# Four-block network on one core: tile 0's attention weights left unnormalised, their sums on GpSimd, other banks and another order

## The chip, the core and the metric

The kernel runs on one core of one Trainium2 chip. A core has TensorE (PE in the rows; PEld is its weight load), VectorE (DVE), ScalarE (ACT), GpSimd (POOL) and SyncE (SP), which run in program order and wait for each other by semaphores. The metric is the device time of one execution in microseconds; smaller is better. All arithmetic is fp32; a matmul shows as two records in the trace.

## What is computed

The input is `x[8, 32, 24, 24]`. Four blocks follow each other: a convolutional attention over 3x3 neighbours, a mixture of experts, a second convolutional block and a feed-forward block, each with a normalisation ahead and a residual. The change is in the first one:

```python
t = jnp.einsum('bchw,oc->bohw', x, W_trans)
q, k, v = jnp.split(t, 3, axis=1)
kn = _neighbors3x3(k)
vn = _neighbors3x3(v)
att = jnp.einsum('bgdhw,bgdnhw->bgnhw', q, kn) / math.sqrt(d)
att = jax.nn.softmax(att, axis=2)
out = jnp.einsum('bgnhw,bgdnhw->bgdhw', att, vn)
...
x = x + _L0_conv_ref(_ln_c(x), L0_conv_W_trans)
```

There are 4 heads of 8 channels; the softmax runs over the 9 neighbours `n`. The second block's normalisation needs the centred `x` and its variance over channels.

## The kernel before

The 8 images are two tiles of 4 images x 32 channels = 128 partitions, with 576 pixels each. A tile's 288-column halves are called g = 0 and 1, its 144-column quarters q = 0 to 3. PSUM has eight banks: `AB` are banks 0 and 1 for tile 0 and 2 and 3 for tile 1, `CD` are 4 and 5, 6 and 7. The program of each engine is written out by hand, in one order for each engine, and semaphores carry the dependences.

- **Front.** `centre`, `variance`, `inverse_std` and `widen` normalise x, `scale` writes `y`, and `qkv_half` multiplies a half by the weights for Q, K or V. TensorE does K and Q of tile 0, V of tile 0, Q and K of tile 1, V of tile 1 (L711 to L727). ScalarE copies Q to `q_sb` (`q_copy`) and V into the padded `vpad`; K goes to `kpad`.
- **Products and head sums.** For each neighbour n, Q times the shifted K: n = 0 to 5 on VectorE (`product`, L1177), 6 to 8 on GpSimd (L424). `head_sum` (L532) adds the 8 channels of a head, in four products for the four quarters, into three banks of three neighbours each.
- **Softmax.** VectorE takes the maximum over banks (L1310, L1312) and subtracts it (L1319), ScalarE takes Exp in three groups of three neighbours (L1057) into `att`, TensorE adds the nine through an identity product (L753), ScalarE takes Ln and Exp of it (L1060, L1062), VectorE multiplies (L1323) into `attn`.
- **Value loop.** `spread(u)` (L555), u = 0 to 5, takes one tile and three neighbours and repeats each head's weight over its 8 channels: four products with 32 rows each, quarter q into bank 4 + q. `terms(u)` (L1188) multiplies the four by the shifted V. A pair of banks is written again once VectorE has read it, so spreads are split in pairs. GpSimd adds three terms (`gsum`, L434, L437), TensorE centres the sums and adds them in `AB` (`add_centred`, L541), on top of the centred x. `keep_clock` (L476) and `keep_clock_beside` (L482) are products of zeros that keep TensorE running.
- **After the loop.** `squares`, `variance(1, t)`, `widen(1, t)` and `scale(1, t)` normalise for the experts' `gate(t)` (L563), then `logits`, `selection` and the blocks behind. `x1_raw` on GpSimd (L443 to L448) adds the uncentred x for a later residual.

```python
def add_centred(t, term, first=False, last=False, halves=(0, 1)):
    for g in halves:
        done = nc.tensor.matmul(PS[:, AB[t][g], 0:HS], con("cen"), term[:, g * HS:(g + 1) * HS],
                                start=first, stop=last, skip_group_check=True)
```

## Time and profile before

| | us |
|---|---|
| median of 3 runs | 123.57 (123.12 to 123.68) |
| the profiled execution | 123.24 |
| its span, first to last instruction | 121.4 |
| PE busy | 109.6 (90%) |
| DVE busy | 66.2 (55%) |
| POOL busy | 46.7 (38%) |
| ACT busy | 43.5 (36%) |
| chain that ended last, by engine | PE 83%, ACT 6%, DVE 5%, issue 3% |

Busy time is the time in which an engine's instructions lie; a busy PE is not PE at its peak, since records of pipelined matmuls overlap. The chain is the work that ended last, followed back from the last instruction: at each step to what released it, or to the instruction before it on its engine. The mean granted clock of TensorE is 0.997 of 2.4 GHz.

### The profile page before, as it was taken

The page shows a single profiled execution, that of the slowest core. Times are in us where ns is not written, and L with a number is a line of the kernel's source. Part 1 is how long each engine was busy: PE and PEld are TensorE (multiplying, and loading weights), DVE is VectorE, ACT ScalarE, POOL GpSimd, SP SyncE. Part 2 cuts the span into 40 slices and gives each one's busy share as a digit, 9 for nine tenths or more (in the row PEclk, how much of TensorE's full clock was granted, in tenths as well). Part 3 has the DMA queues.
Part 4 walks back from the last instruction along what each step waited for, and adds up shares of the span by engine and source line. Part 5 has one row for each costly group of instructions (what it writes and reads, how often), then busy time and mean ns, then how long its engine had stood idle before and what let it go on. Part 6 is the DMA issues. An engine that isn't in the chain of part 4 may idle for free.

```text
span 121.4 us, 2253 instructions
## 1 busy us (share of the span) xinstructions
PE 109.6 (90%) x819; PEld 74.7 (62%) x819; DVE 66.2 (55%) x151; ACT 43.5 (36%) x107; POOL 46.7 (38%) x37
## 2 busy tenths in 40 slices
PE   5889969968989999999999999899999999999850
PEld 4456649664524456557887867584896687644520
DVE  0154998645986791376640431692661185534880
ACT  2454260052000042286473007226215526452914
POOL 8799987000299689999700000000000000044000
PEclk9999999999999999999999999999999999999998
DMA  3997000000000000000000000000000000010005
GB/s 97 338 364 102 0 0 5 5 0 0 0 3 0 0 0 5 0 0 3 0 0 0 0 5 0 0 0 0 5 0 0 0 0 0 16 17 3 0 5 197
DMA packets 3683, 3.55 MB, mean 29 GB/s; under 512 B 2006, under 2 KB 3030, under 8 KB 3672
## 3 DMA queue, kind: packets, MB, share of 16 engines
q1 hardware_dynamic: 3240, 2.90, 8.3%
q10 hardware_dynamic: 432, 0.51, 1.5%
q8 instruction: 7, 0.11, 0.4%
q14 instruction: 4, 0.03, 0.1%
HBM read 2.81 MB, written 0.59 MB: 28 GB/s over the span
## 4 chain that ended last, share of the span: by engine, by line
PE 83%; ACT 6%; DVE 5%; issue 3%; ACTq 1%; DVEq 0%
PE PS L476 9%; PE PS L541 8%; PE PS L555 6%; PE PS L673 6%; PE PS L516 5%; PE PS L510 4%; PE PS L532 4%; PE PS L649 4%; PE PS L659 4%; PE PS L683 3%; PE PS L490 3%; PE PS L909 2%; PE PS L590 2%; PE PS L753 2%; PE PS L581 2%
## 5 line engine op out<-in xcount | busy, mean ns | idle before, releaser
L459 POOL TENSOR_TENSOR y<-h,x 128x576 f32<-128x576 f32 x2 | 2.8, 1400 | 49.2 <-DVE h L1160 49.2
L476 PE MATMUL PS<-spin 128*128 128x288 f32 x40 | 14.4, 476 | 1.3 <-DVE spin L1289 1.2
L1188 DVE TENSOR_TENSOR prods<-PS,vpad 128x432 f32<-128x432 f32 x24 | 13.1, 601 | 2.7 <-PE PS L555 2.3
L434 POOL TENSOR_TENSOR prods<-prods 128x576 f32<-128x576 f32 x6 | 8.4, 1406 | 13.3 <-DVE prods L1188 13.3
L961 ACT ACTIVATE sq<-PS 128x288 f32<-128x288 f32 x12 | 4.9, 412 | 23.0 <-PE PS L541 18.7
L541 PE MATMUL PS<-prods,cst 128*128 128x288 f32 x36 | 10.6, 426 | 0.0
L476 PEld LDWEIGHTS PS<-spin 128*128 128x128 f32 x40 | 7.5, 210 | 4.2 <-DVE spin L1289 1.2
L555 PE MATMUL PS<-attn,wpk 32*128 32x432 f32 x48 | 9.0, 572 | 0.9 <-DVE prods L1188 0.4
L541 PEld LDWEIGHTS PS<-prods,cst 128*128 128x128 f32 x36 | 6.3, 189 | 4.7 <-issue 3.4
L1177 DVE TENSOR_TENSOR prods<-PS,kpad 128x576 f32<-128x576 f32 x12 | 8.2, 750 | 0.6 <-ACT q_sb L1035 0.6
L1153 DVE COPY xc<-PS 128x288 f32<-128x288 f32 x10 | 4.5, 458 | 7.1 <-ACT sq L961 6.8
L424 POOL TENSOR_TENSOR prods<-q_sb,kpad 128x576 f32<-128x576 f32 x6 | 7.7, 1320 | 0.4 <-ACT q_sb L1035 0.3
L516 PE MATMUL PS<-y,qkv_bd 128*128 128x288 f32 x24 | 6.7, 421 | 1.3 <-ACT kpad L1049 0.9
L1255 DVE TENSOR_TENSOR gram<-PS,wpk 117x234 f32<-117x234 f32 x10 | 3.9, 399 | 6.3 <-PE PS L673 6.3
L673 PE MATMUL PS<-U,xT 65*117 65x181 f32 x40 | 7.1, 324 | 0.1
L510 PE MATMUL PS<-rstd,cst 64*128 64x144 f32 x64 | 6.1, 309 | 0.9 <-ACT rstd L977 0.9
L510 PEld LDWEIGHTS PS<-rstd,cst 64*128 64x128 f32 x64 | 4.4, 186 | 3.7 <-issue 1.8
L673 PEld LDWEIGHTS PS<-U,xT 65*117 65x117 f32 x40 | 6.0, 180 | 0.7 <-issue 0.6
L516 PEld LDWEIGHTS PS<-y,qkv_bd 128*128 128x128 f32 x24 | 4.2, 189 | 3.3 <-issue 2.0
L446 POOL TENSOR_TENSOR x<-x,prods 128x576 f32<-128x576 f32 x4 | 6.0, 1502 | 0.3
L555 PEld LDWEIGHTS PS<-attn,wpk 32*128 32x128 f32 x48 | 3.0, 182 | 4.6 <-DVE prods L1188 1.9
L437 POOL TENSOR_TENSOR prods<-prods 128x576 f32<-128x576 f32 x4 | 5.6, 1404 | 0.3
(136 smaller groups left out, 201.2 us busy)
## 6 DMA issues: line engine op xcount, KB each, us to landing
wpk<-in_pack SPq DMA_DIRECT2D x1, 849.0 KB, 6.1
ew<-in_experts SPq DMA_DIRECT2D x2, 256.0 KB, 7.0
U<-in_values SPq DMA_DIRECT2D x2, 162.5 KB
x_in<-in_x SPq DMA_DIRECT2D x2, 144.0 KB, 2.8
x_in<-in_x ACTq DMA_DIRECT2D x1, 288.0 KB, 4.8
result<-y SPq DMA_DIRECT2D x1, 288.0 KB, 2.1
qkv_bd<-in_qkv SPq DMA_DIRECT2D x1, 192.0 KB, 4.4
result<-y SPq DMA_DIRECT2D x1, 192.0 KB, 2.1
```

The lines of the kernel that those rows point to most:

```text
L424: nc.gpsimd.tensor_tensor(prods[:, t, n, :].rearrange("p (r c) -> p r c", c=WW), q_sb[:, t, :].rearrange("p (r c) -> p r c", c=WW), kpad[: ...
L434: nc.gpsimd.tensor_tensor(total, a, prods[:, t, m * TRI + 1, :], ALU.add).then_inc(gsum_rdy[t], 1)
L437: nc.gpsimd.tensor_tensor(a, a, prods[:, t, m * TRI + 2, :], ALU.add).then_inc(gsum_rdy[t], 1)
L446: nc.gpsimd.tensor_tensor(xs[1][:, t, :], xs[1][:, t, :], term, ALU.add).then_inc(x1_sum[t], 1)
L476: nc.tensor.matmul(PS[:, bank, 0:HS], spin[:, 0:P], spin[:, :], start=True, stop=True)
L510: last = nc.tensor.matmul(PS[:, AB[t][g], par * QS:(par + 1) * QS], sel[64 * g:64 * g + 64, par, :], rstd[64 * g:64 * g + 64, t, :], start ...
L516: nc.tensor.matmul(PS[:, bank, 0:HS], qkv_bd[:, w, :], cut(y, t)[:, g, :], start=True, stop=True).then_inc(signal, 1)
L541: done = nc.tensor.matmul(PS[:, AB[t][g], 0:HS], con("cen"), term[:, g * HS:(g + 1) * HS], start=first, stop=last, skip_group_check=True)
L555: nc.tensor.matmul(PS[:, 4 + q, 0:TRI * QS], heads[32 * q:32 * q + 32, t, :], attn[32 * q:32 * q + 32, m * TRI:(m + 1) * TRI, :].rearrange ...
L673: last = nc.tensor.matmul(PS[0:GW, BK[t][GRAM_BANK[k]], i * (GW + V2):(i + 1) * (GW + V2)], xT[:, t, g * GW:(g + 1) * GW], U[:, t, g, :], ...
L1177: nc.vector.tensor_tensor(prods[:, t, n, :].rearrange("p (g r c) -> p g r c", g=2, c=WW), rows24(both(AB[t])), k, ALU.mult).then_inc(prod_ ...
L1188: nc.vector.tensor_tensor(prods[:, t, m * TRI:(m + 1) * TRI, q * QS:(q + 1) * QS].rearrange("p n (r c) -> p n r c", c=WW), PS[:, 4 + q, 0: ...
```

## The change

- **Front.** TensorE widens tile 1's statistics ahead of Q(0), and does K and Q of tile 1 ahead of V(0); V(1) moves behind all head sums, into banks 7 and 0. The copy of K(0) and the first product of tile 0 are done in halves. Head sums are in another order, and the maximum is first taken of bank 4, then of banks 5 and 6.
- **Softmax.** The nine identity products are gone. GpSimd adds `att` in two 128x432 and two 128x144 additions into `wsum`. Tile 0's weights stay unnormalised: `spread` takes `att` for t = 0 and `attn` for t = 1. `attn` is written behind terms(2).
- **Tile 0's sum.** TensorE adds the terms uncentred in `AB[0]` (`add_weighted`): products 0, 1 and 2 one by one, the sums of 3 to 5 and 6 to 8 from GpSimd. The reciprocal of the weight sums is spread over channels (`spread_inverse`, banks 6 and 2), copied by ScalarE to `rw`, and VectorE multiplies the sum by it into `sr` (`scaled_sum`). TensorE centres `sr` (`centre_scaled`), VectorE adds the centred x kept in `xc` (`join`), and ScalarE squares from `xc` instead of PSUM. `x1_raw(0)` is one addition of x and `sr`.
- **Spreads** always go in fours, over banks given by `SPREAD_BANK`; spread(u) for u from 2 on waits for two terms of the spread before, spread(1) for one of them. Two scaled sums, two joins and the pairs of terms interleave on VectorE.
- **Tile 1** is centred term by term as before but without x, which `join(1, 1)` adds; its last halves come in another order around `variance(1, 0)` and `widen(1, 0)`.

```diff
+        SPREAD_BANK = ((2, 3, 7, 0), (4, 5, 6, 2), (7, 3, 4, 5), (2, 3, 6, 7), (4, 5, 2, 3), (6, 7, 4, 5))
+        INV_BANK = (6, 2)
         OUT_AT, TURN_AT = 2 * ER, 4 * ER
-        VBANK, TOKEN_BANK, SCORE_BANK = (7, 6), 4, (4, 6, 5)
+        VBANK, MAB_BANK, TOKEN_BANK, SCORE_BANK = (7, 6, 7, 0), 1, 4, (4, 6, 5)
...
+            pool.wait_ge(sexp_rdy, 2)
+            nc.gpsimd.tensor_tensor(wsum[:, :, :], att[:, 0:TRI, :], att[:, TRI:2 * TRI, :], ALU.add).then_inc(ssum_rdy, 1)
+            pool.wait_ge(sexp_rdy, 3)
+            pool.wait_ge(ssum_rdy, 1)
+            nc.gpsimd.tensor_tensor(wsum[:, :, :], wsum[:, :, :], att[:, 2 * TRI:NBR, :], ALU.add).then_inc(ssum_rdy, 1)
+            for i in (1, 2):
+                pool.wait_ge(ssum_rdy, i + 1)
+                nc.gpsimd.tensor_tensor(wsum[:, 0, :], wsum[:, 0, :], wsum[:, i, :], ALU.add).then_inc(ssum_rdy, 1)
...
+                if t == 0:
+                    pool.wait_ge(sr_rdy, 2)
+                    nc.gpsimd.tensor_tensor(xs[1][:, 0, :], x_in[:, 0, :], sr[:, :], ALU.add).then_inc(x1_rdy[0], 1)
+                    return
...
+            def spread_inverse():
+
+                pe.wait_ge(term_rdy, 4 * 2)
+                pe.wait_ge(srec_rdy, 2)
+                for i, q in enumerate((0, 2, 1, 3)):
+                    if i == 2:
+                        pe.wait_ge(inv_done, 2)
+                    nc.tensor.matmul(PS[:, INV_BANK[q // 2], (q % 2) * QS:(q % 2 + 1) * QS], heads[32 * q:32 * q + 32, 0, :],
+                                     srec[32 * q:32 * q + 32, :], start=True, stop=True).then_inc(inv_done, 1)
+
+            def add_weighted(n, first=False, last=False):
+
+                pe.wait_ge(term_rdy, 4 * (n // TRI + 1))
+                for g in range(2):
+                    done = nc.tensor.matmul(PS[:, AB[0][g], 0:HS], idn, prods[:, 0, n, g * HS:(g + 1) * HS],
+                                            start=first, stop=last, skip_group_check=True)
+                    if last:
+                        done.then_inc(sum_done, 1)
+
+            def centre_scaled():
+
+                for g in range(2):
+                    pe.wait_ge(sr_rdy, g + 1)
+                    nc.tensor.matmul(PS[:, AB[0][g], 0:HS], con("cen"), sr[:, g * HS:(g + 1) * HS],
+                                     start=True, stop=True).then_inc(xc_done[0], 1)
+
+            def spread(u):
 
                 t, m = divmod(u, TRI)
                 if t == 0:
+                    pe.wait_ge(sexp_rdy, m + 1)
+                else:
                     pe.wait_ge(attn_rdy, m + 1)
-                for pair in pairs:
-                    if u >= 1:
-                        pe.wait_ge(term_rdy, 4 * (u - 1) + 2 * pair + 2)
-                    for q in (2 * pair, 2 * pair + 1):
-                        nc.tensor.matmul(PS[:, 4 + q, 0:TRI * QS], heads[32 * q:32 * q + 32, t, :],
-                                         attn[32 * q:32 * q + 32, m * TRI:(m + 1) * TRI, :].rearrange("k n s -> k (n s)"),
-                                         start=True, stop=True).then_inc(spread_done, 1)
+                if u == 0:
+                    pe.wait_ge(v_rdy, 2 * T)
+                elif u == 1:
+                    pe.wait_ge(sdiff_rdy, TRI)
+                    pe.wait_ge(term_rdy, 1)
+                else:
+                    pe.wait_ge(term_rdy, 4 * (u - 1) + 2)
+                if u == 3:
+                    pe.wait_ge(srec_rdy, 4)
+                weights = (att, attn)[t]
+                for q in range(4):
+                    nc.tensor.matmul(PS[:, SPREAD_BANK[u][q], 0:TRI * QS], heads[32 * q:32 * q + 32, t, :],
+                                     weights[32 * q:32 * q + 32, m * TRI:(m + 1) * TRI, :].rearrange("k n s -> k (n s)"),
+                                     start=True, stop=True).then_inc(spread_done, 1)
...
-                last = nc.tensor.matmul(PS[:, VBANK[0], 0:QS], idn, att[:, n, :], start=(n == 0), stop=(n == NBR - 1))
             spread(2)
+            spread_inverse()
+            add_weighted(1)
...
-            act.wait_ge(ssum_done, 1)
-            nc.scalar.activation(lsum[:, :], PS[:, VBANK[0], 0:QS], ACT.Ln).then_inc(lsum_rdy, 1)
-            act.wait_ge(lsum_rdy, 1)
+            act.wait_ge(ssum_rdy, 4)
+            nc.scalar.activation(lsum[:, :], wsum[:, 0, :], ACT.Ln).then_inc(srec_rdy, 1)
+            act.wait_ge(srec_rdy, 1)
             nc.scalar.activation(srec[:, :], lsum[:, :], ACT.Exp, scale=-1.0).then_inc(srec_rdy, 1)
-            squares_keep(1, 0)
+            for g in range(2):
+                act.wait_ge(inv_done, g + 3)
+                nc.scalar.copy(rw[:, g * HS:(g + 1) * HS], PS[:, INV_BANK[g], 0:HS]).then_inc(srec_rdy, 1)
+
+            squares(1, 0, 0)
+            squares(1, 0, 1)
...
+            for g in range(2):
+                dve.wait_ge(k_done[0], g + 1)
+                nc.vector.tensor_copy(inner(kpad, 0)[:, g, :, :], rows24(both(CD[0]))[:, g, :, :]).then_inc(k_rdy[0], 1)
             scale(0, 1)
+            dve.wait_ge(k_rdy[0], 2)
+            for g in range(2):
+                dve.wait_ge(q_rdy[0], g + 1)
+                first_product(g)
...
-            dve.wait_ge(score_rdy, 2)
-            nc.vector.tensor_reduce(smax2[:, 0, :], PS[:, 4:6, 0:TRI * QS].rearrange("p b (m s) -> p s b m", s=QS), AX.XY, ALU.max)
+            dve.wait_ge(score_rdy, 1)
+            nc.vector.tensor_reduce(smax2[:, 0, :], PS[:, 4, 0:TRI * QS].rearrange("p (m s) -> p s m", s=QS), AX.X, ALU.max)
             dve.wait_ge(score_rdy, 3)
-            nc.vector.tensor_reduce(smax2[:, 1, :], PS[:, 6, 0:TRI * QS].rearrange("p (m s) -> p s m", s=QS), AX.X,
+            nc.vector.tensor_reduce(smax2[:, 1, :], PS[:, 5:7, 0:TRI * QS].rearrange("p b (m s) -> p s b m", s=QS), AX.XY,
                                     ALU.max).then_inc(smax_rdy, 1)
...
+            def scaled_sum(g):
+
+                dve.wait_ge(sum_done, g + 1)
+                dve.wait_ge(srec_rdy, 4)
+                nc.vector.tensor_tensor(sr[:, g * HS:(g + 1) * HS], PS[:, AB[0][g], 0:HS], rw[:, g * HS:(g + 1) * HS],
+                                        ALU.mult).then_inc(sr_rdy, 1)
+
             dve.wait_ge(v_rdy, 4)
-            for u in range(5):
-                terms(u)
-            terms(5)
+            terms(0)
+            terms(1)
+            terms(2)
+            dve.wait_ge(srec_rdy, 2)
+            for m in range(TRI):
+                normalised(m)
+            terms(3)
+            terms(4, (0, 1))
+            scaled_sum(0)
+            scaled_sum(1)
+            terms(4, (2, 3))
+            terms(5, (0, 1))
+            join(1, 0)
+            terms(5, (2, 3))
             scale(1, 0)
-            keep(1, 1, 0)
-            keep(1, 1, 1)
+            join(1, 1)
             selection(0)
             scale(1, 1)
```

TensorE at the front, from the first products with the weights (`qkv_bd`) to the first head sums (`32x144`), before; `PS<-rstd` is the widening:

```order
L516 MATMUL PS<-y,qkv_bd 128x288 [waits y_rdy0,qkv_ld]
L516 MATMUL PS<-y,qkv_bd 128x288 [waits y_rdy0] x3
L510 MATMUL PS<-rstd,cst 128x144 [waits xc_kept1,rstd_rdy1]
L510 MATMUL PS<-rstd,cst 128x144 x3
L516 MATMUL PS<-y,qkv_bd 128x288 [waits y_rdy0] x2
L516 MATMUL PS<-y,qkv_bd 128x288 [waits y_rdy1] x2
L516 MATMUL PS<-y,qkv_bd 128x288 [waits y_rdy1,v_rdy]
L516 MATMUL PS<-y,qkv_bd 128x288 [waits y_rdy1]
L516 MATMUL PS<-y,qkv_bd 128x288 [waits k_rdy1,y_rdy1,k_rdy0,pack_ld]
L516 MATMUL PS<-y,qkv_bd 128x288 [waits y_rdy1]
L532 MATMUL PS<-prods,wpk 32x144 [waits prod_rdy0]
```

The same place of the changed kernel:

```order
L539 MATMUL PS<-y,qkv_bd 128x288 [waits y_rdy0,qkv_ld]
L539 MATMUL PS<-y,qkv_bd 128x288 [waits y_rdy0]
L533 MATMUL PS<-rstd,cst 128x144 [waits xc_kept1,rstd_rdy1]
L533 MATMUL PS<-rstd,cst 128x144 x3
L539 MATMUL PS<-y,qkv_bd 128x288 [waits y_rdy0] x2
L539 MATMUL PS<-y,qkv_bd 128x288 [waits y_rdy1] x4
L539 MATMUL PS<-y,qkv_bd 128x288 [waits k_rdy1,y_rdy0,k_rdy0,pack_ld]
L539 MATMUL PS<-y,qkv_bd 128x288 [waits y_rdy0]
L557 MATMUL PS<-prods,wpk 32x144 [waits prod_rdy0]
```

The widening moved ahead of Q(0), four halves of K(1) and Q(1) ahead of V(0), and V(1) is no longer here.

TensorE between the last head sum and the third spread, before (`att,wpk` are the nine identity products, `attn,wpk` the spreads, `spin` the clock keepers):

```order
L541 MATMUL PS<-x_in,cst 128x288 x2
L476 MATMUL PS<-spin 128x288 [waits mab_rdy]
L753 MATMUL PS<-att,wpk 128x144 [waits sexp_rdy] x9
L541 MATMUL PS<-x_in,cst 128x288 x2
L555 MATMUL PS<-attn,wpk 128x432 [waits attn_rdy]
L555 MATMUL PS<-attn,wpk 128x432 x3
L482 MATMUL PS<-spin 128x224 x3
L555 MATMUL PS<-attn,wpk 128x432 [waits term_rdy,attn_rdy]
L555 MATMUL PS<-attn,wpk 128x432
L482 MATMUL PS<-spin 128x224
L555 MATMUL PS<-attn,wpk 128x432 [waits term_rdy,attn_rdy]
```

The same place of the changed kernel, up to the inverse spread (L578); L585 is `add_weighted`, L615 `spread`:

```order
L794 MATMUL PS<-wpk 65x65
L499 MATMUL PS<-spin 128x288 x2
L615 MATMUL PS<-att,wpk 128x432 [waits v_rdy,sexp_rdy]
L615 MATMUL PS<-att,wpk 128x432 x3
L499 MATMUL PS<-spin 128x288 [waits mab_rdy]
L615 MATMUL PS<-att,wpk 128x432 [waits term_rdy,sdiff_rdy,sexp_rdy]
L615 MATMUL PS<-att,wpk 128x432 x3
L499 MATMUL PS<-spin 128x288
L585 MATMUL PS<-prods,wpk 128x288 [waits term_rdy]
L585 MATMUL PS<-prods,wpk 128x288
L615 MATMUL PS<-att,wpk 128x432 [waits term_rdy,sexp_rdy]
L578 MATMUL PS<-srec,wpk 128x144 [waits srec_rdy,term_rdy]
```

The spreads now wait for Exp (`sexp_rdy`) and not for normalised weights (`attn_rdy`).

VectorE in the value loop, before (`prods<-PS,vpad` are the terms):

```order
L1319 TENSOR_TENSOR att<-PS,smax 128x432 x2
L1323 TENSOR_TENSOR attn<-att,srec 128x432 [waits srec_rdy]
L1323 TENSOR_TENSOR attn<-att,srec 128x432 x2
L1188 TENSOR_TENSOR prods<-PS,vpad 128x3x144 [waits spread_done,v_rdy]
L1188 TENSOR_TENSOR prods<-PS,vpad 128x3x144 [waits spread_done] x23
L1160 TENSOR_TENSOR y<-PS,xc 128x288 [waits wide_done0,xc_kept0] x2
```

The same place of the changed kernel:

```order
L1365 TENSOR_TENSOR att<-PS,smax 128x432 x2
L1232 TENSOR_TENSOR prods<-PS,vpad 128x3x144 [waits spread_done,v_rdy]
L1232 TENSOR_TENSOR prods<-PS,vpad 128x3x144 [waits spread_done] x11
L1370 TENSOR_TENSOR attn<-att,srec 128x432 [waits srec_rdy]
L1370 TENSOR_TENSOR attn<-att,srec 128x432 x2
L1232 TENSOR_TENSOR prods<-PS,vpad 128x3x144 [waits spread_done] x6
L1377 TENSOR_TENSOR sr<-PS,rw 128x288 [waits srec_rdy,sum_done] x2
L1232 TENSOR_TENSOR prods<-PS,vpad 128x3x144 [waits spread_done] x4
L1270 TENSOR_TENSOR xc<-PS,xc 128x288 [waits xc_done0] x2
L1232 TENSOR_TENSOR prods<-PS,vpad 128x3x144 [waits spread_done] x2
L1197 TENSOR_TENSOR y<-PS,xc 128x288 [waits wide_done0,xc_kept0] x2
```

The normalising products stand in the middle of the terms, and the scaled sums and joins between the later ones.

## Rows read from the trace of the kernel before

**Rows 1.** Chain of waits in order of time, front: start us, us, what.

```profile
9.27 2.18 PE PS L516 x8
11.45 0.70 PE PS L510 x8
...
18.72 3.37 PE PS L532 x104
...
22.11 1.06 DVE smax L1310
23.16 0.53 DVE smax L1312
```

**Rows 2.** The same chain through the softmax.

```profile
24.06 0.62 DVE att L1319
...
24.70 0.57 ACT att L1057
...
25.32 2.49 PE PS L753 x18
...
28.15 0.33 ACT srec L1062
...
29.17 1.01 PE PS L555 x8
```

**Rows 3.** The same chain in the value loop and up to the first gate.

```profile
30.18 1.33 PE PS L482 x6
...
36.23 1.17 PE PS L541 x4
37.40 1.03 PE PS L555 x8
...
39.60 0.92 PE PS L555 x4
...
45.98 0.38 PE PS L500 x8
...
49.47 0.70 PE PS L510 x8
...
51.34 0.69 PE PS L563 x4
...
52.06 0.49 ACT logit L984
```

**Rows 4.** Timeline: start us, us, engine, line, operation, out<-in, count [idle before <-releaser].

```profile
11.07 0.81 ACT L1035 COPY q_sb<-PS 128x288 f32<-128x288 f32 x2 [1.37 <-PE PS L516]
13.39 4.79 DVE L1177 TENSOR_TENSOR prods<-PS,kpad 128x576 f32<-128x576 f32 x7
16.73 3.88 POOL L424 TENSOR_TENSOR prods<-q_sb,kpad 128x576 f32<-128x576 f32 x3 [0.34 <-ACT q_sb L1035]
28.50 1.65 DVE L1323 TENSOR_TENSOR attn<-att,srec 128x432 f32<-128x432 f32 x3 [2.81 <-ACT srec L1062]
30.26 2.87 DVE L1188 TENSOR_TENSOR prods<-PS,vpad 128x432 f32<-128x432 f32 x5
```

**Rows 5.** Timeline of GpSimd and VectorE, additions alone and beside each other.

```profile
33.98 1.40 POOL L437 TENSOR_TENSOR prods<-prods 128x576 f32<-128x576 f32 x1
55.34 1.80 POOL L446 TENSOR_TENSOR x<-x,prods 128x576 f32<-128x576 f32 x1
55.06 0.82 DVE L1203 SCALAR_TENSOR_TENSOR pick<-rest,prob 64x576 f32<-64x576 f32 x1 [0.28 <-ACT prob L989]
61.17 0.74 DVE L1203 SCALAR_TENSOR_TENSOR pick<-rest,prob 64x576 f32<-64x576 f32 x1
```

**Rows 6.** Groups by line: count | busy us, mean ns of one | idle before.

```profile
L1188 DVE TENSOR_TENSOR prods<-PS,vpad 128x432 f32<-128x432 f32 x24 | 13.1, 601 | 2.7 <-PE PS L555 2.3
L1160 DVE TENSOR_TENSOR y<-PS,xc 128x288 f32<-128x288 f32 x8 | 3.3, 447 | 4.3 <-PE PS L510 4.3
```

**Rows 7.** Windows: us, busy us of PE, PEld, DVE, ACT, POOL, then PEclk, DMA.

```profile
15.00:17.40 2.40, 1.46 (x6) 0.68 (x4) 2.40 (x4) 1.58 (x4) 2.06 (x3) 1.00 0.00 0
22.10:25.30 3.20, 2.08 (x22) 1.19 (x12) 3.12 (x6) 0.60 (x2) 0.00 (x0) 1.00 0.02 5
```

More of the change, by code:

```diff
@@ L456, in _ @@
+            gsum(0, 1)
+            gsum(0, 2)
+            gsum(1, 0)
+            gsum(1, 1)
+            last_gsum()
+            x1_raw(0)
+            x1_raw(1)
             for t in range(T):
@@ L747, in _ @@
-            head_sum(1, 5)
-            add_centred(0, x_in[:, 0, :], first=True)
-            pe.wait_ge(mab_rdy, 1)
-            keep_clock(1, VBANK[0])
-            for n in range(NBR):
-                pe.wait_ge(sexp_rdy, n // TRI + 1)
-                last = nc.tensor.matmul(PS[:, VBANK[0], 0:QS], idn, att[:, n, :], start=(n == 0), stop=(n == NBR - 1))
-            last.then_inc(ssum_done, 1)
-            add_centred(1, x_in[:, 1, :], first=True)
-            spread(0)
-            keep_clock_beside(3, AB[1][1])
@@ L759, in _ @@
-            spread(1, (0,))
-            keep_clock_beside(1, AB[1][1])
-            spread(1, (1,))
+            nc.tensor.matmul(PS[0:V2A, MAB_BANK, 0:V2A], con("wa", R2), con("wb", R2), start=True, stop=True).then_inc(mab_done, 1)
+            keep_clock(2, SPREAD_BANK[0][1])
+            spread(0)
+            pe.wait_ge(mab_rdy, 1)
+            keep_clock(1, MAB_BANK)
+            spread(1)
+            keep_clock(1, MAB_BANK)
+            add_weighted(0, first=True)
             spread(2)
+            spread_inverse()
@@ L772, in _ @@
-            pe.wait_ge(gsum_rdy[0], 5)
-            add_centred(0, prods[:, 0, 6, :], last=True)
-            spread(5, (1,))
+            add_weighted(6, last=True)
+            spread(5)
+            centre_scaled()
+            pe.wait_ge(term_rdy, 4 * 5)
             pe.wait_ge(gsum_rdy[1], 2)
-            add_centred(1, prods[:, 1, 0, :])
+            add_centred(1, prods[:, 1, 0, :], first=True)
+            pe.wait_ge(term_rdy, 4 * 5 + 2)
+            for n in (6, 7, 8):
+                add_centred(1, prods[:, 1, n, :], halves=(0,))
@@ L777, in _ @@
             variance(1, 0)
-            for g in range(2):
-                pe.wait_ge(term_rdy, 4 * 5 + 2 * g + 2)
-                for n in (6, 7, 8):
-                    add_centred(1, prods[:, 1, n, :], halves=(g,))
+            pe.wait_ge(gsum_rdy[1], 4)
+            add_centred(1, prods[:, 1, 3, :], last=True, halves=(0,))
+            add_centred(1, prods[:, 1, 3, :], halves=(1,))
             widen(1, 0)
-            pe.wait_ge(gsum_rdy[1], 4)
-            add_centred(1, prods[:, 1, 3, :], last=True)
+            pe.wait_ge(term_rdy, 4 * 5 + 4)
@@ L785, in _ @@
+            for n in (6, 7, 8):
+                add_centred(1, prods[:, 1, n, :], last=(n == 8), halves=(1,))
             gate(0)
@@ L961, in squares @@
                 nc.scalar.activation(cut(sq, t)[:, g, :], src, ACT.Square).then_inc(sq_rdy[t], 1)
-            def keep(t, g):
-                nc.scalar.copy(cut(xc, t)[:, g, :], PS[:, AB[t][g], 0:HS]).then_inc(xc_kept[t], 1)
-            def squares_keep(i, t):
-                for g in range(2):
-                    squares(i, t, g)
-                    keep(t, g)
             def inverse_std(i, t):
@@ L1034, in q_copy @@
                     act.wait_ge(q_done[t], g + 1)
-                    half = nc.scalar.copy(cut(q_sb, t)[:, g, :], PS[:, AB[t][g], 0:HS])
-                half.then_inc(q_rdy[t], 1)
+                    nc.scalar.copy(cut(q_sb, t)[:, g, :], PS[:, AB[t][g], 0:HS]).then_inc(q_rdy[t], 1)
             def v_copy(i):
@@ L1050, in _ @@
             q_copy(1)
-            v_copy(2)
-            v_copy(3)
+            for i in range(2 * T):
+                v_copy(i)
             act.wait_ge(mab_done, 1)
-            nc.scalar.copy(mab[:, :], PS[0:V2A, VBANK[0], 0:V2A]).then_inc(mab_rdy, 1)
+            nc.scalar.copy(mab[:, :], PS[0:V2A, MAB_BANK, 0:V2A]).then_inc(mab_rdy, 1)
             for m in range(TRI):
@@ L1178, in product, with first_product, terms @@
                                         ALU.mult).then_inc(prod_rdy[t], 1)
-            def terms(u):
+            def first_product(g):
+                half = nc.vector.tensor_tensor(prods[:, 0, 0, g * HS:(g + 1) * HS].rearrange("p (r c) -> p r c", c=WW),
+                                               rows24(both(AB[0]))[:, g, :, :], kpad[:, 0, g * (HH // 2):(g + 1) * (HH // 2), 0:WW], ALU.mult)
+                if g == 1:
+                    half.then_inc(prod_rdy[0], 1)
+            def terms(u, quarters=(0, 1, 2, 3)):
                 t, m = divmod(u, TRI)
-                for q in range(4):
+                for q in quarters:
                     dve.wait_ge(spread_done, 4 * u + q + 1)
@@ L1341, in _ @@
             pooled_experts(1)
-            add_experts(0)
+            join(2, 0)
             expert_rows(1)
@@ L1346, in _ @@
             scale_to_patches(0)
-            add_experts(1)
+            join(2, 1)
             dve.wait_ge(ones_set, 1)
```

125 lines of the change are left out of this document (51 added, 74 removed).

## The prediction

> **What bounds the kernel now.** I read the chain of waits first, then the busy rows of the engines that it names. The chain is TensorE for most of the span, and two places before 55 us cost time there. The first is the softmax. The last head sum ends at 22.09, and then the path leaves TensorE: two maxima and the combined one up to 24.06 [rows 1], then subtraction, Exp, nine TensorE products that sum the weights, Ln and Exp of the reciprocal, a normalising product, and only at 29.17 the first spread [rows 2]. From the last head sum to the first spread 7.08 us pass. The second is the front: V halves stand ahead of tile 1's K and Q, so the head sums begin late and TensorE is still at them, 18.72 to 22.09 without a gap [rows 1], when the last product is long there (20.84: seven from 13.39 on and four more at 0.67 [rows 4]). From 29.17 on TensorE takes spreads and centred sums in turn, up to tile 0's gate at 51.34 [rows 3], and from there it is on the path nearly all the time, with small detours, so that what the gate and tile 1's statistics gain is handed on to the end. The profiled execution took 123.24 us, 0.33 under the median; 1.84 of it lie outside the span. My sum is made against 123.24, and I let its result stand for the median too, since 0.33 is small beside the range.
>
> **Front: a change of order.** TensorE now does K(0), the widening for tile 1, Q(0), K(1), Q(1), V(0), and then head sums. Each 288-column half costs 2.18 / 4 = 0.545 us [rows 1]. The widening (0.70) moves ahead of Q(0), so Q(0) starts at about 11.07 instead of 10.33. VectorE uses that time for the two K copies and tile 1's scaling, so after the halved first product the long run of products starts at about 13.13 instead of 13.39. One product per 0.67 us (seven in 4.79, the last one 0.75) [rows 4], and no wait for tile 1, put the last VectorE product at 20.58. GpSimd waits for the second Q half (about 12.8 instead of 12.53); its six products of about 1.29 each [rows 4] end at 20.56. The head sums start at 15.35, each 3.37 / 13 = 0.26 [rows 1], overtake nothing after 18 us and wait for each product: the last two end at 21.15, against 22.09. The cover here is the product chain; if VectorE lost 0.5 us in it, the end would move by 0.5. The max of the one bank is now taken before the last head sum, and only the two-bank one (1.06) stands behind it, not 1.06 + 0.53 [rows 1]. With the combining step the subtraction starts at 22.60 instead of 24.06: **-1.46**.
>
> **Softmax: the normalisation leaves the path.** Before, from the subtraction to the first spread: 29.17 - 24.06 = 5.11 [rows 2]. After, the spread for tile 0 takes unnormalised weights, so only subtraction (0.62), Exp (0.57) and the hops remain: 1.26, and spread(0) starts at 23.86. TensorE's V(1) halves, the mab product and two clock-keeping products fill 21.15 to about 23.7, just under it. **-3.85.** The weight sums go to GpSimd: two 128x432 adds and two 128x144 adds. The nearest row is 1.40 for 128x576 [rows 5]; by width they are 1.05 and 0.35, which gives sums at 27.35 and the reciprocal at 28.05. The consumer, the spread of the reciprocal, waits for the eighth term at 29.40, so that costs nothing. If each of the four cost a whole 1.40, the reciprocal would come at 31.0 and cost 1.5. I take 0, because time grows with width in the nearest row; a gain there is excluded, as the term wait stands anyway.
>
> **Value loop.** VectorE: a term costs 13.1 / 24 = 0.546 [rows 6], the first comes 1.09 after its spread starts (30.26 [rows 4] - 29.17). A spread of four costs 1.03 [rows 3] on TensorE; before, three of six went out as pairs (0.92 each [rows 3]) because the banks were not free. A two-half sum costs 1.17 [rows 3]; six halves in a row 49.47 - 46.36 = 3.11, so 0.52 each; one clock-keeping product 1.33 / 3 = 0.44 to 0.58 (rounded up for a change of shape). The walk, each start being the later of TensorE free and the term that it waits for:
> - spread(0) 23.86, terms from 24.95; spread(1) waits for the first term, 25.59; sum of product 0 at 27.24; spread(2) 28.41; terms(2) from 29.50, where VectorE stalls 0.15.
> - The inverse spread, four small K=32 products with a wait after the second, has no row. From below 0.70 (the widening, [rows 3]), from above 0.70 plus twice 0.74, the lag from a Q half's start (10.33) to its copy (11.07, [rows 4]), that is 2.2. I take 0.95, nearest to the widening: 29.44 to 30.4. Products 1 and 2 until 32.55.
> - VectorE normalises tile 1's weights, three in 1.65 [rows 4], 31.70 to 33.35, which before stood on the path. spread(3) 32.55, terms(3) 33.64. Sum of product 3 (GpSimd ready at 32.3), one clock keeper, spread(4) 35.33, terms(4) 36.42 (stall 0.6).
> - Sum of product 6 until 37.53, spread(5) 37.60. Two scaled sums on VectorE at 0.45 each [rows 6], two terms, two terms, the join of xc 2 x 0.43, two terms: until 42.5. Here VectorE carries 1.7 us that did not stand in the loop before.
> - TensorE: centring of the scaled sum until 39.8, tile 1's first sum, three halves, variance(1,0) at 42.4, 3 and 3, widen(1,0) 43.9, three halves, gate(0) at 46.25.
>
> Spread(0) to gate(0): 51.34 - 29.17 = 22.17 before, 46.25 - 23.86 = 22.39 after: **+0.22**. Tile 1's second half is squared only after VectorE joined it, in front of the logits on ScalarE: the logits follow the gate by 1.05, not by 52.06 - 51.34 = 0.72 [rows 3]: **+0.33**. GpSimd's x1 ends near 51, sooner than before, and stays hidden.
>
> **Sum:** -1.46 - 3.85 + 0.22 + 0.33 = -4.76; 123.24 - 4.76 = **118.5**.
>
> **A rule that speaks against it.** VectorE's scalar product of two SBUF operands took 0.82 beside GpSimd's adds and 0.74 without; GpSimd's add that ran beside it took 1.80, against 1.40 [rows 5]. The three normalising products now run beside GpSimd's group sums; before, GpSimd was idle there. By the rows: VectorE +0.1 each, GpSimd +0.4 each; the add of product 6 has about 0.9 us of slack, so little is lost. The Trainium skill, "SBUF — State Buffer", section "Who interferes with whom", says that a VectorE instruction with two SBUF inputs and a GpSimd instruction that reads SBUF share a port, and that whoever issues second is blocked entirely. By that rule the loop could be held for whole instructions; the row shows a smaller loss on VectorE's side.
>
> **The rivals.**
> 1. *Port lock.* The normalising products and GpSimd's adds exclude each other. If VectorE goes first, GpSimd loses 1.85, the sum of tile 0's last group comes at 37.0 and TensorE waits 0.7: 119.1. If GpSimd slips an add (1.40) ahead of each, terms(3) starts 3.4 late: 121.9. For it: the 1.80; against it: only 0.08 on VectorE.
> 2. *VectorE alone bounds the loop*: the inverse at 0.70 and no stall at terms(2) to (4). The terms then end 1.0 us sooner: 117.4. For it: the six banks let a spread run while terms of the one before are read; against it: TensorE's sums of four halves stand between the spreads, and their price is a row's.
> 3. *The change doesn't do what it says*: spread(0) starts early, but the terms wait again, for each spread with its sums in front, as the pairs before; the value loop grows by 2 to 5.5: 120.5 to 124. For it: in the kernel before, terms and pairs waited for each other all through the loop; against it: no spread there had a bank of its own.
> 4. *Slower than before: the clock.* Between 18 and 21 us TensorE has eight head sums of 0.26 in 3.2 us, 64%. Stretches at 61% (15.0 to 17.4) and 65% (22.1 to 25.3) kept a granted clock of 1.00 [rows 7], the 2.4 GHz level, so I give it little. If it fell to 1.2 GHz there, matmul time would double (estimate). It decides against the change once about 4.8 us of TensorE work on the path runs at the low level; the loop holds some 22, so if it fell for the loop, 130 and more.
>
> **How the numbers follow.** The forecast, 117.5 to 120.0, has 0.60: above it stand the inverse or the GpSimd sums at their upper bounds (+1.25, +1.5), below it the VectorE stalls closed. Port lock 0.13 (119.1 to 121.9). VectorE as the bound 0.08 (116.8 to 117.5). Not as said 0.11 (120.5 to 124; 0.05 of it above 122.95). Clock 0.08. The range 117.0 to 121.2 leaves out the clock (0.08), most of rival 3 (0.07), the far end of rival 1 (0.03) and 0.02 below, 0.20 in all. Measurements of this kernel tell about 0.5%, 0.6 us, from no change, so faster begins at 122.95. Faster: 0.60 + 0.13 + 0.08 + 0.06 = 0.87; within: 0.05; slower: 0.08, the clock.
>
> **What would show it.** The last head sum's end near 21.1 and the subtraction at 22.6; spread(0) at 23.9 right behind the first Exp; the inverse spread near 29.4 without a wait for ScalarE's reciprocal; gaps between terms(2), (3) and (4) of 0.1 to 0.6; gate(0) at 46.2 and the tail after it unchanged in length. The prediction is wrong if the chain shows TensorE waiting for GpSimd's group sums, if the normalising products are longer than 0.7 or lie apart, or if a stretch has a granted clock below 1.00.

## The result, and the profile after

Four executions of the changed kernel took 121.42, 122.34, 127.72 and 128.56 us, median 125.03, against 123.57 (123.12 to 123.68) before; the two long ones ran at mean granted clocks of 0.936 and 0.925 and the comparison leaves them out, which gives a ratio of 0.9865, 95% interval 0.9822 to 0.9909. So the change gained 1.4%, some 1.7 us, where the sum had 4.76. The forecast was 118.5, with a range of 117.0 to 121.2: too low against the median, and too low against the two shorter executions as well. The profiled execution took 122.34, its span 120.5, and 1.84 lie outside the span, as before.

The chain of waits of the changed kernel comes first (start us, us, what). It answers to [rows 1 to 3].

```profile
10.13 1.21 PE PS L539 x4
...
21.52 0.74 PE PS L557 x16
...
22.28 1.07 DVE smax L1358
...
23.72 0.62 DVE att L1365
...
24.98 1.09 PE PS L615 x8
...
32.62 4.54 DVE attn L1370 x3
37.16 1.04 DVE prods L1232 x2
...
38.34 1.01 PE PS L615 x8
...
47.45 1.67 PE PS L566 x6
...
49.99 0.48 ACT logit L1019
...
52.97 1.39 DVE pick L1247
...
54.49 1.20 PE PS L641 x12
...
113.11 2.76 PE PS L963 x21
115.88 0.73 issue
```

Read it by stages. Each stage ends where the next begins, so the columns add up to the spans. Gate(0) stands at the end of the sum ahead of it (47.45 + 1.67); the turn of the picks is the product that transposes them (L641). "Predicted" is the prediction's sum laid over the stages of before; "without the lock" is the experiment below that puts the reciprocal into PSUM.

| stage, us | before | predicted | after | without the lock |
|---|---|---|---|---|
| start of span to first q/k half | 9.27 | 9.27 | 10.13 | 9.10 |
| to the subtraction | 14.79 | 13.33 | 13.59 | 13.59 |
| to spread(0) | 5.11 | 1.26 | 1.26 | 1.26 |
| to gate(0) | 22.17 | 22.39 | 24.14 | 21.84 |
| to the logits | 0.72 | 1.05 | 0.87 | 0.86 |
| to the turn of the picks | 4.25 | 4.25 | 4.50 | 4.51 |
| to the end of the span | 65.09 | 65.09 | 66.01 | 65.84 |
| span | 121.4 | 116.64 | 120.5 | 117.0 |

The softmax term is exact. Of the 3.86 by which the span missed, 1.75 lie in the value loop, 0.92 in the tail, 0.86 ahead of the first product, 0.26 in the front and 0.25 at the picks; the logits gave 0.18 back. The last column's tail is no better than the third's because the clock falls at the end of that execution too (0.50 from 110 to 112 us).

The timeline shows what stands behind the loop's 1.75 (start us, us, engine, line, operation, out<-in, count).

```profile
27.95 1.05 POOL L442 TENSOR_TENSOR wsum<-wsum 128x144 f32<-128x144 f32 x2
31.85 1.41 POOL L450 TENSOR_TENSOR prods<-prods 128x576 f32<-128x576 f32 x1
32.54 4.62 DVE L1370 TENSOR_TENSOR attn<-att,srec 128x432 f32<-128x432 f32 x3
33.21 1.76 POOL L448 TENSOR_TENSOR prods<-prods 128x576 f32<-128x576 f32 x1
35.05 1.64 POOL L450 TENSOR_TENSOR prods<-prods 128x576 f32<-128x576 f32 x1
38.34 1.01 PE L615 MATMUL PS<-attn,wpk 32*128 32x432 f32 x8 [2.02 <-DVE prods L1232]
52.33 1.41 POOL L469 TENSOR_TENSOR x<-x,prods 128x576 f32<-128x576 f32 x1
52.97 1.38 DVE L1247 SCALAR_TENSOR_TENSOR pick<-rest,prob 64x576 f32<-64x576 f32 x1 [0.29 <-ACT prob L1024]
```

The three normalising products of tile 1 take 4.62 instead of 1.65 [rows 4]. Their single durations, from the view of that line (duration ns min/median/max, first and last start):

```profile
L1370 DVE TENSOR_TENSOR attn<-att,srec x3: 1177/1797/1801, 32.5 to 35.4; 128x432 f32<-128x432 f32 x3
```

Beside them lie GpSimd's group sums. The first of these ends at 33.26, the second at 34.97, the third at 36.69; VectorE's products end at about 33.7, 35.5 and 37.2, each 0.5 behind the end of an add. The two engines take turns. The first product waits 0.72 for the add that is running, each of the other two, which need about 0.55 alone (1.65 for three [rows 4]), waits for a whole add, and the next add waits a little for the product (1.76 and 1.64 instead of 1.41). The spread that needs the terms behind them starts at 38.34, after 2.02 us in which TensorE waits for VectorE. The same happens to the picks: the add runs from 52.33 to 53.74, the pick that starts at 52.97 waits 0.77 for its end and then needs about 0.6, together 1.38 against 0.82 and 0.74 before [rows 5].

Windows of the changed kernel (from:to, length, busy us of PE, PEld, DVE, ACT, POOL, then granted clock, DMA, GB/s): the gap in the loop, then the end.

```profile
36.00:39.00 3.00, 0.98 (x10) 0.34 (x8) 3.00 (x5) 0.00 (x0) 0.70 (x1) 1.00 0.00 0
...
112.00:114.00 2.00, 2.00 (x22) 1.21 (x23) 1.74 (x8) 1.52 (x5) 0.00 (x0) 0.78 0.00 0
114.00:116.00 2.00, 2.00 (x20) 0.82 (x16) 1.45 (x6) 0.00 (x0) 0.00 (x0) 0.50 0.03 8
```

The gap does not lower the clock (1.00). At the end it falls to 0.50, the 1.2 GHz level, and the last large product with its lag takes 2.76 + 0.73 there, where the kernel before took 2.12 + 0.13.

### The profile page after: what moved, and what is told of

Its sections match the earlier page's. It is cut to its first block, busy times and chain, and to the rows that moved or that the text cites. A ratio compares the mean times of both kernels' runs of the same rounds, so it can differ in the third digit from the quotient of the medians.

```text
span 120.5 us, 2249 instructions
## 1 busy us (share of the span) xinstructions
PE 109.3 (91%) x809; PEld 73.1 (61%) x809; DVE 70.9 (59%) x157; ACT 43.7 (36%) x107; POOL 44.5 (37%) x37
## 4 chain that ended last, share of the span: by engine, by line
PE 68%; DVE 19%; ACT 6%; issue 4%; ACTq 1%; DVEq 0%
PE PS L499 9%; PE PS L733 6%; DVE prods L1214 6%; PE PS L566 4%; PE PS L615 4%; DVE attn L1370 4%; PE PS L533 4%; PE PS L513 4%; PE PS L709 4%; PE PS L719 4%; PE PS L743 3%; DVE prods L1232 3%; PE PS L963 2%; PE PS L953 2%; PE PS L650 2%
## 5 line engine op out<-in xcount | busy, mean ns | idle before, releaser
L499 PE MATMUL PS<-spin 128*128 128x288 f32 x46 | 16.5, 473 | 1.3 <-DVE spin L1333 1.2
L499 PEld LDWEIGHTS PS<-spin 128*128 128x128 f32 x46 | 8.4, 207 | 5.4 <-issue 2.4
L1005 ACT ACTIVATE sq<-xc 128x288 f32<-128x288 f32 x8 | 3.3, 441 | 16.7 <-DVE xc L1270 16.7
L1190 DVE COPY xc<-PS 128x288 f32<-128x288 f32 x8 | 3.7, 458 | 7.6 <-ACT sq L1005 7.4
L448 POOL TENSOR_TENSOR prods<-prods 128x576 f32<-128x576 f32 x4 | 6.0, 1497 | 4.1 <-DVE prods L1232 4.0
L450 POOL TENSOR_TENSOR prods<-prods 128x576 f32<-128x576 f32 x4 | 5.9, 1466 | 0.3
L557 PE MATMUL PS<-prods,wpk 128*32 128x144 f32 x144 | 5.5, 290 | 0.4 <-DVE prods L1214 0.4
L585 PE MATMUL PS<-prods,wpk 128*128 128x288 f32 x20 | 5.8, 423 | 0.0
L566 PE MATMUL PS<-prods,cst 128*128 128x288 f32 x20 | 5.5, 416 | 0.0
L1010 ACT ACTIVATE lnv<-PS,cst 128x144 f32<-128x144 f32 x8 | 3.0, 381 | 6.6 <-PE PS L523 6.6
L557 PEld LDWEIGHTS PS<-prods,wpk 128*32 128x32 f32 x144 | 3.9, 109 | 2.2 <-DVE prods L1214 2.2
```

The source lines that it names most:

```text
L448: nc.gpsimd.tensor_tensor(a, a, prods[:, t, m * TRI + 1, :], ALU.add).then_inc(gsum_rdy[t], 1)
L450: nc.gpsimd.tensor_tensor(a, a, prods[:, t, m * TRI + 2, :], ALU.add).then_inc(gsum_rdy[t], 1)
L499: nc.tensor.matmul(PS[:, bank, 0:HS], spin[:, 0:P], spin[:, :], start=True, stop=True)
L557: last = nc.tensor.matmul(PS[32 * q:32 * q + 32, SCORE_BANK[n // TRI], (n % TRI) * QS:(n % TRI + 1) * QS], hsum[:, t, :], prods[:, t, n, q ...
L585: done = nc.tensor.matmul(PS[:, AB[0][g], 0:HS], idn, prods[:, 0, n, g * HS:(g + 1) * HS], start=first, stop=last, skip_group_check=True)
```

## The experiments

**The theory** from this profile: the normalising products and GpSimd's adds exclude each other (the prediction's first rival, its dear end; "the lock" below), and this alone is what the loop lacks. **The rivals**: the gap that it leaves at TensorE lowers the clock later in the execution; or the value loop is slower for its own reasons (banks, order).

**The same kernel again**, no edit.

> The changed kernel itself, beside the others on one chip. Its profile showed the three normalising products at 1.18, 1.80 and 1.80 us and a granted clock of 0.78 and 0.50 in two stretches near the end; of four executions two took 121.4 and 122.3 us and two 127.7 and 128.6, with mean granted clocks of 0.999, 0.983, 0.936 and 0.925. Port-lock theory: the three products take 4.6 us again. Clock theory A (the clock falls because TensorE stands idle for 2 us in the value loop, at 36 to 38 us): about half of the executions are long again, at a mean clock near 0.93. Clock theory B (the first look was an accident): all executions near 121.5, clock 0.99.

121.31 us median (121.14 to 122.48, six runs), ratio 0.9763 (0.9696 to 0.9831) to the kernel before on this chip, which took 125.01 at the median here. This chip is also that of the next three experiments; in the later ones the kernel before took 123.57 or 123.72, so their ratios can't be set beside these. The normalising products again took 4.62, so they are no accident of one trace. No mean clock lay under 0.98, against the theory that the gap brings that in half of the executions.

**The reciprocal read from PSUM.** ScalarE copies it once into a free PSUM bank; the normalising product then has one operand in SBUF and one in PSUM. The copy, VectorE's wait for it and spread(4)'s wait for the last normalising product, so that the bank is free, are all that is added; nothing else moves.

```diff
+            act.wait_ge(term_rdy, 11)
+            nc.scalar.copy(PS[:, 4, 0:QS], srec[:, :]).then_inc(rcp_rdy, 1)
...
-                 srec[:, :].unsqueeze(1).to_broadcast(part), ALU.mult).then_inc(attn_rdy, 1)
+                 PS[:, 4, 0:QS].unsqueeze(1).to_broadcast(part), ALU.mult).then_inc(attn_rdy, 1)
...
+                if u == 4:
+                    pe.wait_ge(attn_rdy, TRI)
```

> ScalarE copies the reciprocal into PSUM (bank 4, between the terms of spread 2 and spread 4), and the normalising products read it there, so they have one SBUF operand and not two. Port-lock theory: the three take 1.65 to 1.75 us and not 4.6, GpSimd's adds beside them 1.40 each; TensorE no longer stands idle ahead of spread(4), and spread(0) to gate(0) falls from 24.1 to about 22.2; the span falls by 1.5 to 2.0 us against the changed kernel, to about 119.5 us. Rival (GpSimd was just slow there, or VectorE waits for something else): the three still take over 3 us and nothing changes. Clock theory A: without the idle gap the long executions vanish. Theory that the clock falls from what happens near the end: they stay.

119.18 us median (118.79 to 124.9, six runs), ratio 0.958 (0.9518 to 0.9642). Its timeline:

```profile
30.81 1.41 POOL L450 TENSOR_TENSOR prods<-prods 128x576 f32<-128x576 f32 x1
31.11 0.28 ACT L1102 COPY PS<-srec 128x144 f32<-128x144 f32 x1
31.51 1.62 DVE L1374 TENSOR_TENSOR attn<-att,PS 128x432 f32<-128x432 f32 x3
32.18 1.40 POOL L448 TENSOR_TENSOR prods<-prods 128x576 f32<-128x576 f32 x1
```

Beside the same adds the three products take 1.62, and the adds keep their 1.40 and 1.41. Its chain of waits through the loop is TensorE alone from the second spread on:

```profile
22.69 0.62 DVE att L1369
...
23.95 1.09 PE PS L617 x8
...
32.56 0.94 PE PS L617 x8
...
34.67 0.38 PE PS L505 x2
...
44.12 1.67 PE PS L566 x6
```

Spread(0) to gate(0): 44.12 + 1.67 - 23.95 = 21.84, against 24.14 with the lock. So the lock cost 2.30 on the path out of 3.00 of VectorE's time, and the loop by itself is 0.55 shorter than predicted. That is shown: only the place of one operand differs, with the copy and the waits that it needs. That GpSimd was just slow there is out too: its adds take 1.40 and 1.41.

**The lock put into the kernel before.** Three GpSimd adds, whose results nothing uses at that point, run beside the normalising products of the kernel before, which there stand alone on the path.

```diff
+            pool.wait_ge(lsum_rdy, 1)
+            for extra in (xs[2][:, 0, :], xs[2][:, 1, :], xs[3][:, 0, :]):
+                nc.gpsimd.tensor_tensor(extra, x_in[:, 0, :], x_in[:, 1, :], ALU.add)
```

> The kernel before with three 128x576 additions on GpSimd, into buffers that nothing reads then, started just ahead of the normalising products (which run there with GpSimd idle, 1.65 us for three). It measures the disputed cost by itself. Port-lock theory: the three products take 4 to 5 us, each ending with one of GpSimd's additions, but the first spread needs only the first of them, so the time grows by 1 to 3 us. Rival (two SBUF operands cost VectorE some 0.1 us each, as the row 0.82 against 0.74 let me think): 1.7 to 2.0 us, time within 0.3 us.

130.22 us median (129.61 to 130.69), ratio 1.0453 (1.0364 to 1.0542): slower by more than expected. Its timeline:

```profile
28.35 4.85 POOL L431 TENSOR_TENSOR x<-x_in 128x576 f32<-128x576 f32 x3 [7.57 <-ACT lsum L1064]
28.66 5.00 DVE L1327 TENSOR_TENSOR attn<-att,srec 128x432 f32<-128x432 f32 x3 [2.81 <-ACT srec L1066]
```

The windows behind it (columns as above):

```profile
30.00:34.00 4.00, 2.34 (x14) 1.37 (x14) 4.00 (x4) 0.00 (x0) 3.20 (x2) 1.00 0.00 0
34.00:39.00 5.00, 4.16 (x14) 1.59 (x14) 3.05 (x7) 0.00 (x0) 2.80 (x2) 0.66 0.01 2
39.00:45.00 6.00, 5.05 (x17) 2.19 (x16) 3.06 (x6) 0.00 (x0) 4.20 (x3) 0.50 0.00 0
```

The same three products take 5.00 in a kernel without any of the change, so the lock itself is shown a second time. The total went past the 1.0 to 3.0 that were expected, as the second spread also waits, for terms behind all three products:

```profile
34.84 1.14 PE PS L559 x4
```

From the first q/k half to it, it is 34.84 - 9.43 = 25.41, against 31.53 - 9.27 = 22.26 in the chain of the kernel before. The clock reads 1.00 up to there, from 34 to 35 us too, so the lock alone costs 3.15. Up to gate(0) the difference grows to 7.26. The other 4.11 fall where the clock reads 0.66 and 0.50, behind a stretch in which TensorE had work for 2.34 of 4.00 us. (In the changed kernel the clock stayed at 1.00 behind 0.98 of 3.00 us, so such a stretch alone does not explain the fall.) How the 4.11 split between the clock and the later terms was not separated.

**The gap filled.** Five products instead of one keep TensorE busy ahead of the late spread; the lock stays.

```diff
-            keep_clock_beside(1, AB[0][1])
+            keep_clock_beside(5, AB[0][1])
```

> The changed kernel with five clock-keeping products of zeros ahead of spread(4) where it has one, some 1.8 us of TensorE work in the 2.0 us in which it stood idle; the normalising products still take 4.6 us. Clock theory A (the idle gap): no execution is long, all near 121.5, mean clock 0.99 or more. Theory that the clock falls from what happens near the end: long executions stay. Neither expects the time of an undisturbed execution to change by more than 0.3 us.

121.23 us median (120.66 to 122.5), ratio 0.9733 (0.9668 to 0.9798). TensorE's busy time in the stretch rose from 0.98 to 2.49 of 3.00 us:

```profile
36.00:39.00 3.00, 2.49 (x17) 1.55 (x16) 2.89 (x6) 0.00 (x0) 0.39 (x2) 1.00 0.00 0
```

The clock is 1.00 with and without the filling, and the time is that of the same kernel again (121.31). In neither of the two did the clock fall for long, so they alone can't tell whether the gap brings that. But the gap is not needed for it: one of the six executions with the reciprocal in PSUM, which has no gap, took 124.9 at a mean clock of 0.936. The theory that the gap lowers the clock later has no support.

**Also the picks freed.** On top of the reciprocal in PSUM, GpSimd's last sums of tile 1 wait for the picks of tile 1.

```diff
+                pool.wait_ge(pick_rdy[1], 1)
```

> The variant with the reciprocal in PSUM, in which in addition GpSimd holds its four additions for tile 1's x1 back until tile 1's pick is written (they are wanted some 15 us later). In both looks at the changed order the pick of tile 0, a VectorE product of two SBUF operands, took 1.38 us beside these additions and 0.74 with GpSimd idle, and TensorE waited for it. Port-lock theory: the pick takes 0.74, its consumer on TensorE starts 0.4 to 0.6 us sooner, 118.4 to 118.8 us. Rival (the pick is covered by the clock-keeping products in front of its consumer): no change, 119.1.

119.06 us median (118.38 to 124.3, six runs), ratio 0.9614 (0.9581 to 0.9646). The timeline has the pick at its length alone, and the sums later:

```profile
50.61 0.75 DVE L1252 SCALAR_TENSOR_TENSOR pick<-rest,prob 64x576 f32<-64x576 f32 x1 [0.28 <-ACT prob L1027]
...
57.63 1.40 POOL L465 TENSOR_TENSOR x<-x_in,prods 128x576 f32<-128x576 f32 x1 [12.08 <-DVE pick L1252]
```

From the first q/k half to the turn of the picks it is 51.90 - 10.07 = 41.83, against 51.16 - 9.10 = 42.06: 0.23, where the pick alone was 0.63 shorter and 0.4 to 0.6 were expected. The chain shows why: the rival's cover, three clock-keeping products, now ends last.

```profile
50.24 1.65 PE PS L500 x6
```

In the total, 0.23 can't be told from the reciprocal alone.

**Clock keepers in the last step**, three small products ahead of the wait for the token, on top of it.

```diff
+                    wait_for(pe, relu_a[0], nf * 4 + 2)
+                    for i in range(3):
+                        nc.tensor.matmul(PS[:, BK[0][1], F1W[0]:512], spin[:, 0:P], spin[:, 0:512 - F1W[0]], start=False, stop=True,
+                                         skip_group_check=True)
```

> The same, with three clock-keeping products of 128 columns in the feed-forward step, between the token's product and the second part of the first layer, where TensorE waits for the token. Theory that the granted clock falls near the end because TensorE is thin there: the clock stays at 1.00 to the end, the mean clock of all short executions rises from 0.985 to 0.995 to 0.998, and 0.3 to 0.9 us are won where it had fallen. Rival (the fall has its cause earlier, or none in the program): the clocks scatter as before and the products cost 0 to 0.5 us. Neither says that the rare long executions with 0.94 vanish.

119.14 us median (118.49 to 124.32), ratio 0.9635 (0.9607 to 0.9663). No gain. The profile of the kernel without these keepers reads a clock of 1.00 from 106 to 116 us, so there was nothing to win in it; whether the keepers hold the clock in the executions that lose it there is not settled.

**The front of the kernel before**, with the reciprocal in PSUM: K(0), Q(0), V(0), Q(1), K(1) again, and ScalarE's copies of V(0) with them; V(1), the halved first product, the order of the head sums and the maxima are left as changed.

```diff
-            widen(0, 1)
             for g in range(2):
                 qkv_half(0, 0, g, AB[0][g], q_done[0])
+            widen(0, 1)
+            v_half(0)
+            v_half(1)
...
-            v_half(0)
-            v_half(1)
```

> The variant with the reciprocal in PSUM, but TensorE's front in the order of the kernel before (Q of tile 0, widening, V of tile 0, Q and K of tile 1), with V of tile 1 still behind the head sums. It splits the gain of the front. If the order of K and Q matters, the subtraction comes 0.7 to 0.9 us later and the whole 0.7 to 0.9 us longer. If it is the V halves of tile 1 that leave the front (1.21 us of TensorE) and the order of the maxima, it comes 0.1 to 0.4 us later.

118.91 to 125.94 us in four runs, median 125.54. The stage it was meant for is clear of the rest: from the first q/k half to the subtraction 14.08, against 13.59 with the new order and 14.79 before. So the new order of K and Q is worth 0.49, between the 0.7 to 0.9 and the 0.1 to 0.4 that were expected, and all that was left as changed (V(1), the halves, the order of sums and maxima) 0.71 together; in sum 1.20, not 1.46. The total hangs on another place, which the windows of this execution show:

```profile
68.00:70.00 2.00, 2.00 (x13) 1.75 (x14) 0.40 (x1) 1.00 (x2) 0.00 (x0) 1.00 0.00 0
70.00:72.00 2.00, 2.00 (x11) 1.61 (x10) 0.00 (x0) 1.28 (x3) 0.00 (x0) 0.68 0.00 0
72.00:74.00 2.00, 2.00 (x13) 0.81 (x12) 0.89 (x2) 0.11 (x1) 0.00 (x0) 0.50 0.00 0
...
84.00:86.00 2.00, 2.00 (x13) 0.79 (x11) 0.52 (x1) 1.19 (x3) 0.00 (x0) 0.91 0.00 0
```

Between 70 and 85 us the clock lies at its lower level (0.50, 1.2 GHz), though TensorE is busy for 2.00 of 2.00 us in the row ahead, and this code is the same in the changed kernel.

**The same kernel once more**, to tell whether the older front leads to that.

> The same kernel as old_front. There three executions of four took 125.5 to 125.9 with mean granted clocks of 0.938 and one 118.91; the profiled one shows the clock at 0.50 from 72 to 84 us, in code that all these kernels share. Theory E (the older front leads to that fall in most executions): most of its executions here are again about 125.5. Theory R (the fall comes to any of these kernels in about one execution of six, as in 4 of 26 of the kernel before and 6 of 34 of the changed one and its other variants): none to two of six are that long, the median is 118.9 to 119.3.

120.01 us median (118.79 to 125.4, six runs), ratio 0.9703 (0.966 to 0.9745); a further single execution, for which no expectation was written, took 119.56. The median lies above the expected 118.9 to 119.3, but five of the six lie at 118.79 to 120.66 with the clock at 0.98 or more, so the older front does not lead to the fall in most executions. That it makes it more frequent is not excluded: it came in four of these eleven, against the 6 of 34 named above. Its profiled execution kept 1.00 from the start to 114 us, and its chain gives the front again, 23.21 - 9.12 = 14.09:

```profile
9.12 2.18 PE PS L539 x8
...
23.21 0.62 DVE att L1371
```

Why the clock falls at about 70 us in some executions stays open. The kernel before has executions of 130.1 to 130.3 us at a mean clock of 0.94 too, so the change is not needed for it.

**Spreads held until all terms are read.** On top of the reciprocal in PSUM, each spread waits for all four terms of the one before, as if the banks were not free.

```diff
-                elif u == 1:
+                else:
                     pe.wait_ge(sdiff_rdy, TRI)
-                    pe.wait_ge(term_rdy, 1)
-                else:
-                    pe.wait_ge(term_rdy, 4 * (u - 1) + 2)
+                    pe.wait_ge(term_rdy, 4 * u)
```

> The variant with the reciprocal in PSUM, but each spread waits for all four terms of the spread before it, so that spreads and terms no longer overlap over the six banks. Theory that the overlap keeps the value loop as short as it is although VectorE carries more: spread(0) to gate(0) grows by 3 to 5 us (five spreads, each with 1.0 to 1.1 us from its start to its first term that now stands alone, less what TensorE's sums hide). Rival (TensorE's own work sets the loop): it grows by less than 1 us.

124.44 us median (124.17 to 124.68), ratio 1.0079 (1.0051 to 1.0108): the gain is gone. Its chain shows spread and terms by turns:

```profile
24.53 1.09 PE PS L615 x8
...
25.63 2.16 DVE prods L1234 x4
...
27.92 1.01 PE PS L615 x8
...
49.40 1.65 PE PS L566 x6
```

Spread(0) to gate(0) is 49.40 + 1.65 - 24.53 = 26.52, 4.68 more than with the early spreads, within the 3 to 5 expected. This is the mechanism of the prediction's third rival, put into the kernel, and its price is within the 2 to 5.5 that it named. So the change does what it says; without the early spreads it would have gained nothing, even with the lock gone.

## Why the prediction was wrong

- **Front, -1.46**: measured 14.79 - 13.59 = -1.20. The mechanism was right and the size 0.26 too large. Counted from the first q/k half, the last VectorE product ended within 0.03 of the walk (21.47 - 10.13 = 11.34, against 20.58 - 9.27 = 11.31); behind it the last two head sums took 0.74 with 0.05 of hop, where the walk had 21.15 - 20.58 = 0.57, from the mean of thirteen in a row.
- **Softmax, -3.85**: right to 0.01. From the subtraction to spread(0) only subtraction, Exp and hops remain (1.26), and GpSimd's weight sums cost nothing: the reciprocal was done at 29.71, ahead of its reader. The two 128x144 adds took 1.05 together, 0.53 each and not 0.35; the long ones 1.11 and 1.10, near the 1.05 taken.
- **Value loop, +0.22: the step that failed.** "By the rows: VectorE +0.1 each, GpSimd +0.4 each; the add of product 6 has about 0.9 us of slack, so little is lost." Measured: VectorE +1.0 each, 3.00 in all, 2.30 of it on the path; the products lasted 1.18, 1.80 and 1.80, past the 0.7 that the prediction had named as a sign of being wrong. The row from which the price was read (pick 0.82, add 1.80 [rows 5]) is the same lock, but lacks the add ahead of it. The timeline of the kernel before has it:

```profile
53.86 1.40 POOL L443 TENSOR_TENSOR x<-x_in,prods 128x576 f32<-128x576 f32 x1
```

This add ended at 55.26. The pick began at 55.06, 0.20 ahead of that end, so it could lose no more; then it was ahead of the next add (55.34), and that one paid 0.40. In the loop the first product comes 0.72 ahead of an add's end, and the second and third each meet an add that has just begun, so VectorE waits for nearly a whole add of 1.41 twice (1.80 - 0.55 = 1.25). One favourable meeting of one instruction was taken for the price of three in a row.

- The Trainium skill, "SBUF — State Buffer", section "Who interferes with whom", adds to this: "Issue order, not op shape, decides who blocks." The traces agree on both sides: the add of 1.80 began behind the pick, the pick of 1.38 behind an add of 1.41. And that section's way out, at most one SBUF input on VectorE, gives 1.62 for three here.
- **The first rival** named both sides and had a chance of 0.13. The mechanism of its dear end is what happened; that its 121.9 lies within half a microsecond of the profiled execution is partly luck. It had terms(3) 3.4 late; from spread(0) on they came at 37.16 - 24.98 = 12.18, against 33.64 - 23.86 = 9.78 in the walk, so 2.40. The remainder of the miss lies in the first matmuls and in the clock at the end, which the rival did not have.
- **Logits, +0.33**: measured 0.87 - 0.72 = +0.15. Right in kind, smaller in size.
- **The tail "unchanged in length"**: wrong by 0.25 at the picks, which meet the lock again, as GpSimd's add is already running when the pick comes, and by 0.92 behind them, where the clock is at 0.78 and 0.50 from 112 to 116 us. The kernel before and the same kernel again show 1.00 there, and the same kernel again has a tail of 119.6 - 54.31 = 65.29; so 0.72 is a matter of the execution, and 0.20 stays unexplained. The fourth rival had the clock in another place (18 to 21 us, where it stayed at 1.00).
- **Ahead of the first product, +0.86**, no term of the prediction: see the last section.

Without the lock, the prediction's own walk nearly holds: the subtraction at 22.69 (22.60 predicted), spread(0) at 23.95 (23.86), spread(3) at 32.56 (32.55), gate(0) at 45.79 (46.25), and 119.18 for the total. Some of this is errors that cancel: this execution began its first q/k half 0.17 sooner than the walk's, which hides most of the front's 0.26, and the loop is 0.55 shorter, as the clock keeper took 0.38 and not 0.58 and three of the spreads 0.94 and not 1.03. The second rival, VectorE as the bound, is out, since TensorE alone is on the chain there.

## What to carry to other kernels

When work moves beside other work, ask of each VectorE instruction with two operands in SBUF whether GpSimd is adding at that time; a row of a collision shows the cost of one meeting, so read the start times of both, and of the instruction ahead of each, before a price is taken from it. Several in a row can each pay a whole instruction of the other engine. If they must overlap, put one operand in PSUM, also at the price of a copy by an idle engine (0.28 here for 2.30). A step that leaves the path is worth its full length only if the engine that still does it is not shared where it lands.
